# Attention kernel on one core: the second batch's score products in three-part stacks of 96 rows, filled by DMA

## The chip, the cores and the metric

One core of one Trainium2 chip. The metric is the device time of one execution in microseconds (us); lower is better.

## The reference, cut to what matters

The kernel computes two layers over x (32 batches of 256 nodes, 128 features): a graph convolution with small LSTMs, then Chebyshev-like mixing, four-head masked attention and an MLP. The change is in the attention scores:

```python
q = (x1 @ Wq).reshape(B, N, H, hd).transpose(0, 2, 1, 3)      # H = 4 heads of hd = 32
k = (x1 @ Wk).reshape(B, N, H, hd).transpose(0, 2, 1, 3)
scores = jnp.einsum('bhnd,bhmd->bhnm', q, k) / np.sqrt(hd).astype(np.float32)
scores = jnp.where(adjacency[None, None] > 0, scores, jnp.float32(-1000000000.0))
attn = jax.nn.softmax(scores, axis=-1)
```

## The kernel before

The attention stage takes two batches (512 nodes) as a unit, 16 units one after the other, from about 450 us to 824 us of the span. Q and K of a unit lie transposed in SBUF, the feature on the partition, each split into a high and a low float32r part; a score is the mask (identity times mask, in bf16) plus three products in one PSUM group: high by high, high by low and low by high. The products have 32 rows, one head each, and are issued in pairs of two heads, which lie on different rows of TensorE. A unit has four tiles of 128 queries, s = 0 and 1 of its first batch, s = 2 and 3 of its second; each tile's scores come in two halves of two heads. TensorE runs in program order through a fixed interleaving (`body`) of the scores, the transposes of the probabilities, the products with V, and the projections of the neighbouring units. ScalarE makes the high parts from PSUM and VectorE the low ones; the scores of a unit start right after its low part of K, and its second batch's scores come a good half unit later. The SyncE queue has no work in this stage.

Of the kernel before, what the change touches and what calls it, by code (L numbers as in the profile page):

```python
# [5 lines left out]
F32 = mybir.dt.float32  # L6
F32R = mybir.dt.float32r
# [7 lines left out]
P = 128  # L15
NB, T, D = 32, 256, 128
# [3 lines left out]
UW = UB * T  # L20
UNITS = NB // UB
# [5 lines left out]
HEADS, HD = 4, 32  # L27
HID = 256
SCALE = HD ** -0.5
MASKED = -(2.0 ** 100)  # L30
I, F, G, O = range(4)


LANES = 2
# [60 lines left out]
def build(nc, d, out):  # L95
    with ExitStack() as top:
        def sem(name):
            return top.enter_context(nc.semaphore(name))

        def count(name, per=1):  # L100
            return Count(sem(name), per)

        def sb(name, shape, dt=F32, ctx=top):
            return ctx.enter_context(nc.sbuf_tensor(name, shape, dt))
# [137 lines left out]
        with ExitStack() as ctx:  # L242
# [65 lines left out]
            with nc.Block() as block:  # L308
                @block.sync
                def _(sp):  # L310
                    def x_chunk(c):
                        tiles = slice(c * CHUNK, (c + 1) * CHUNK)
                        sp.dma_start(X[:, tiles, :], d["x"][:, tiles, :]).then_inc(x_loaded[c], 16)

                    sp.dma_start(adjT[:], d["adjT"]).then_inc(adjT_loaded, 16)
                    x_chunk(0)
                    sp.dma_start(adj_sb[:], d["adj"]).then_inc(adj_loaded, 16)
                    sp.dma_start(Wg[:], d["Wg"]).then_inc(gcn_loaded, 16)
                    sp.dma_start(bg0[:], d["bg0"].to_broadcast([P, D])).then_inc(gcn_loaded, 16)
                    sp.dma_start(cols[:], d["cols"]).then_inc(gcn_loaded, 16)  # L320
                    for c in range(1, CHUNKS):
                        x_chunk(c)
                    sp.dma_start(W_raw[:, 0, :], d["Wih"]).then_inc(weights_loaded, 16)
                    sp.dma_start(W_raw[:, 1, :], d["Whh"]).then_inc(weights_loaded, 16)
                    sp.dma_start(bias_raw[:], d["lstm_b"]).then_inc(weights_loaded, 16)
# [301 lines left out]
        with ExitStack() as ctx:  # L627
# [42 lines left out]
            with nc.Block() as block:  # L670
                @block.tensor
                def _(pe):
# [3 lines left out]

                    def step(L, n):
                        p, _, _, t = STEPS[n]
                        N = width(n)
                        pe.wait_ge(gate_act[L][O].sem, gate_act[L][O].done(0, n))  # L680
# [32 lines left out]
                @block.scalar  # L713
                def _(act):
                    for L in range(LANES):
                        tanh_made[L].start(act)
                        for g in range(4):
                            gate_act[L][g].start(act)
                    dst = {I: "gi", F: "gf", G: "gg", O: "go"}

                    def gates(L, n):
                        p, _, _, t = STEPS[n]
                        N = width(n)
                        act.wait_ge(cell_made[L].sem, cell_made[L].done(0, n))
                        act.wait_ge(h_made[L].sem, h_made[L].done(0, n))
                        for g in ((I, G, F, O) if t else (I, G, O)):
                            seen = recurrent(n + 1) if g == F else n + 1
                            if g == O:
                                act.wait_ge(h_lo[L].sem, h_lo[L].done(0, splits(n)))
                            act.wait_ge(gate_mm[L][g].sem, gate_mm[L][g].done(0, seen))  # L730
                            a = nc.scalar.activation(buf[dst[g]][:, L, 0:N], ps[:, 4 * L + g, 0:N],  # L731
                                                     ACT.Tanh if g == G else ACT.Sigmoid,
                                                     bias=bias[:, 4 * (p - 1) + g:4 * (p - 1) + g + 1])
                            a.then_inc(gate_act[L][g].sem, 1)

                    def tanh_cell(L, n):
                        N = width(n)
                        act.wait_ge(cell_made[L].sem, cell_made[L].done(0, n + 1))
                        nc.scalar.activation(buf["tc"][:, L, 0:N], buf["cell"][:, L, 0:N],  # L739
                                             ACT.Tanh).then_inc(tanh_made[L].sem, 1)  # L740

                    walk_steps(gates, tanh_cell)
# [201 lines left out]
        with ExitStack() as ctx:  # L944
# [11 lines left out]
            nm1 = sb("nm1", [P, 2, UT], F32, ctx)  # L956
            q = [sb(f"q_{n}", [P, UW], F32R, ctx) for n in ("hi", "lo")]
            k_ = [sb(f"k_{n}", [P, UW], F32R, ctx) for n in ("hi", "lo")]

            V3 = sb("V3", [P, 2, 3, UT, HEADS, HD + 1], BF16, ctx)  # L960
            zero = sb("zero", [P, HD], F32, ctx)
# [29 lines left out]
            q_lo = count("q_lo")  # L991
            k_hi = count("k_hi")
            k_lo = count("k_lo")
# [4 lines left out]
            s_half = count("s_half", UT)  # L998
            s_mm = count("s_mm", UT)
# [13 lines left out]
            x2T_mm = count("x2T_mm")  # L1013
            x2T_out = count("x2T_out")
            v_ones = sem("v_ones")
            PS_T, PS_O, PS_G = 4, 6, 7


            hid = sb("hid", [P, 2, 2, UW], F32, ctx)
            y3 = sb("y3", [P, 2, UT, D], F32, ctx)  # L1020
            z3 = sb("z3", [P, 2, UT, D], F32, ctx)
            res = sb("res", [P, 2, UT, D], F32, ctx)
# [32 lines left out]
            def scores(s):  # L1055
                return ps[:, 2 * (s % 2):2 * (s % 2) + 2, :].rearrange("p a (b c) -> p (a b) c", b=2)

            def head(j):

                return j // 2 + 2 * (j % 2)  # L1060

            with nc.Block() as block:
                @block.sync
                def _(sp):
                    for s in range(2):
                        stored[s].start(sp)
                    with sp.Fori(0, UNITS // 2) as g:
                        for s in range(2):
                            sp.wait_ge(res_made.sem, res_made.done(g * 2 + s))
                            sp.dma_start(out[:, bass.ds(g * (2 * UT) + s * UT, UT), :],  # L1070
                                         res[:, s, :, :]).then_inc(stored[s].sem, 16)
                    for s in range(2):
                        sp.wait_ge(stored[s].sem, stored[s].done(UNITS // 2 - 1))
# [104 lines left out]
                def _(act):  # L1178
# [40 lines left out]

                    def qkv(unit, par):  # L1220
                        act.wait_ge(q_mm.sem, q_mm.done(unit))
                        nc.scalar.activation(q[0][:], ps[:, 0, :], ACT.Copy, scale=SCALE).then_inc(q_hi.sem, 1)
                        act.wait_ge(k_mm.sem, k_mm.done(unit))
                        nc.scalar.activation(k_[0][:], ps[:, 1, :], ACT.Copy).then_inc(k_hi.sem, 1)
                        act.wait_ge(v_mm.sem, v_mm.done(unit))
                        act.wait_ge(o_mm.sem, o_mm.done(unit - 2))
                        nc.scalar.activation(V3[:, par, 0, :, :, 0:HD].rearrange("p a h c -> p (a h) c"),
                                             ps[:, PS_G, :].rearrange("p (a c) -> p a c", c=HD),
                                             ACT.Copy).then_inc(v_1.sem, 1)
# [47 lines left out]
                    normalise(0, 0, t1, z1)  # L1277
                    turn_x1(0, 0)
                    qkv(0, 0)
                    xp(1)  # L1280
                    exps(0, 0)
# [177 lines left out]
                def _(pe):  # L1459
# [60 lines left out]
                    def score(unit, s, half):  # L1520


                        if s == 0 and half == 0:
                            pe.wait_ge(q_lo.sem, q_lo.done(unit))
                            pe.wait_ge(k_lo.sem, k_lo.done(unit))
                        if half == 0:
                            pe.wait_ge(exp_made.sem, exp_made.done(unit, s - 1))
                        else:
                            pe.wait_ge(s_half.sem, s_half.done(unit, s + 1))
                        b, qt = divmod(s, 2)  # L1530
                        for bank in range(2):
                            nc.tensor.matmul(scores(s)[:, 2 * bank + half, :], identb[:], maskb[:, qt, :],  # L1532
                                             start=True, stop=False)
                        for n, (a, c) in enumerate(((0, 0), (0, 1), (1, 0))):
                            for bank in range(2):
                                j = 2 * bank + half
                                rows_h = slice(head(j) * HD, (head(j) + 1) * HD)
                                last = nc.tensor.matmul(scores(s)[:, j, :], q[a][rows_h, s * P:(s + 1) * P],  # L1538
                                                        k_[c][rows_h, b * T:(b + 1) * T], start=False, stop=n == 2)
                        last.then_inc((s_half if half == 0 else s_mm).sem, 1)  # L1540
# [150 lines left out]
```

## Time and profile before

| what | value |
|---|---|
| time, median of 3 (lowest to highest) | 906.0 us (904.9 to 907.33) |
| profiled execution | 906.09 us, its span 904.3 us, mean granted clock 0.966 |
| busy over the span: PE, PEld, DVE, ACT, POOL | 90%, 73%, 75%, 67%, 42% |
| start of one unit's second-batch masks to the next unit's (602.57 us to 625.70 us) | 23.1 us |
| end of the low part of K to the first score product of the second batch: first unit | 451.94 us to 459.88 us |
| the same, a middle unit | 612.83 us to 626.01 us |
| the same, last unit | 798.38 us to 805.38 us |
| making the low part of K | 680 ns, once a unit |

The span is from the first to the last instruction of the profiled execution. PE is TensorE's matmuls, PEld its weight loads, DVE VectorE, ACT ScalarE, POOL GpSimd, SP SyncE. In the timeline each line is a start, a duration from the first start to the last end, and a number of instructions; as matmuls overlap, the start of the next line tells more than the duration.

### The profile page before, as it was taken

To read this page: it belongs to the slowest core of one execution; us is meant where nothing else is said; L and a number is where in the kernel's file an instruction comes from. 1 tells how busy PE (TensorE), PEld (TensorE's weight loads), DVE (VectorE), ACT (ScalarE), POOL (GpSimd) and SP (SyncE) were. 2 spreads that over 40 slices of the span, in tenths; PEclk is the share of its full clock that TensorE was granted. 3 is DMA by queue.
4 is the path that set the end of the run, shared out by engine and by line. 5 is a ranking of instruction groups with operands and counts; after the bars stand their busy time and mean duration, and the time that the engine had idled before them with its cause. 6 is when DMAs were issued, how large, how long until landed. Compare 5 with 4: busy or idle time off the path is not lost.

```text
span 904.3 us, 19975 instructions
## 1 busy us (share of the span) xinstructions
PE 813.0 (90%) x7059; PEld 655.9 (73%) x7059; DVE 676.2 (75%) x1575; ACT 602.7 (67%) x1236; POOL 377.0 (42%) x441
## 2 busy tenths in 40 slices
PE   4999969899999989983499999999999999997993
PEld 4999957677788867763277777778787777775662
DVE  6799849977777776667167777777777777774996
ACT  1677759867566455544277777777777877765674
POOL 5378600000002230007233665656666666644776
PEclk9999989999999999997699999999999999998997
DMA  8000000000000000010000000000000000000112
GB/s 311 1 2 1 1 1 1 0 1 1 1 0 1 1 1 0 1 51 2 0 2 2 3 2 1 0 0 0 0 0 0 0 0 0 1 3 1 47 58 82
DMA packets 5814, 13.10 MB, mean 14 GB/s; under 512 B 897, under 2 KB 2049, under 8 KB 5505
## 3 DMA queue, kind: packets, MB, share of 16 engines
q1 hardware_dynamic: 5760, 12.41, 3.7%
q8 instruction: 31, 0.51, 0.2%
q14 instruction: 23, 0.18, 0.1%
HBM read 8.21 MB, written 4.19 MB: 14 GB/s over the span
## 4 chain that ended last, share of the span: by engine, by line
PE 14%; POOL 12%; issue 10%; DVE 8%; ACT 7%; POOLq 0%; DVEq 0%; ACTq 0%
PE ps L1565 2%; PE ps L1483 2%; PE ps L1504 2%; ACT prob L1235 2%; POOL z L1102 2%; POOL rs L1093 2%; PE ps L1538 2%; POOL X L1129 2%; POOL x L1104 2%; POOL V L1116 2%; ACT probT L1244 2%; ACT z L1216 2%; POOL V L1118 1%; DVE bn L1447 1%; DVE y L1443 1%
## 5 line engine op out<-in xcount | busy, mean ns | idle before, releaser
L687 PE MATMUL ps<-Hhi,WX 128*128 128x512 f32 (+2 forms) x460 | 153.3, 398 | 10.2 <-ACT go_l L731 5.6
L1235 ACT ACTIVATE prob<-ps,negmax 128x256 f32<-128x256 f32 x256 | 100.6, 488 | 24.1 <-DVE negmax L1361 24.0
L687 PEld LDWEIGHTS ps<-Hhi,WX 128*128 128x128 f32 x460 | 87.8, 191 | 35.4 <-ACT go_l L731 12.1
L731 ACT ACTIVATE l_room<-ps,bias 128x512 f32<-128x512 f32 (+2 forms) x98 | 66.0, 673 | 64.7 <-PE ps L687 62.6
L1369 DVE TENSOR_TENSOR probT<-ps,probT 128x512 f16<-128x512 f32 x128 | 82.4, 685 | 35.5 <-ACT probT L1244 35.5
L796 POOL TENSOR_TENSOR Hsum<-Hhi,Hlo 128x512 f32<-128x512 f32 x12 | 18.6, 1572 | 201.3 <-DVE Hlo L784 201.3
L1361 DVE TENSOR_REDUCE negmax<-ps 128x4 f32<-128x1024 f32 x64 | 78.1, 1220 | 23.2 <-PE ps L1538 22.4
L687 PE MATMUL ps<-Hlo,WX 128*128 128x512 f32 (+2 forms) x230 | 90.9, 395 | 0.0
L687 PE MATMUL ps<-hhi_l,WH 128*128 128x512 f32 (+2 forms) x256 | 75.2, 396 | 7.2 <-DVE hhi_l L782 7.2
L1565 PEld LDWEIGHTS ps<-V,probT 128*128 128x128 f16 x2560 | 70.9, 96 | 14.0 <-issue 9.1
L1565 PE MATMUL ps<-V,probT 128*128 128x33 bf16 x2560 | 76.1, 178 | 5.3 <-DVE probT L1369 4.3
L1244 ACT ACTIVATE probT<-ps 128x512 f16<-128x512 f32 x128 | 69.6, 605 | 4.9 <-PE ps L1549 4.9
L1549 PE MATMUL ps<-ident,prob 128*128 128x128 f32 x512 | 68.1, 276 | 0.6 <-ACT prob L1235 0.6
L774 DVE TENSOR_TENSOR go_l<-go_l,gg_l 128x512 f32<-128x512 f32 (+2 forms) x62 | 46.0, 741 | 22.9 <-ACT gg_l L739 22.2
L687 PEld LDWEIGHTS ps<-hhi_l,WH 128*128 128x128 f32 x256 | 48.4, 192 | 19.7 <-DVE hhi_l L782 11.0
L739 ACT ACTIVATE gg_l<-cell_l 128x512 f32<-128x512 f32 (+2 forms) x66 | 39.9, 625 | 29.4 <-DVE cell_l L763 29.0
L1549 PEld LDWEIGHTS ps<-ident,prob 128*128 128x128 f32 x512 | 55.6, 141 | 0.9 <-ACT prob L1235 0.9
L1090 POOL TENSOR_TENSOR ve<-mo,eps 128x4 f32<-128x4 f32 x32 | 6.5, 203 | 116.4 <-DVE mo L192 116.4
L1102 POOL TENSOR_TENSOR z<-z,l_room 128x512 f32<-128x512 f32 x32 | 40.7, 1271 | 33.1 <-ACT z L1216 33.1
L687 PEld LDWEIGHTS ps<-Hlo,WX 128*128 128x128 f32 x230 | 43.9, 191 | 8.5
L1532 PE MATMUL ps<-maskb,identb 128*128 128x256 bf16 x256 | 49.0, 273 | 0.9 <-issue 0.6
L1538 PE MATMUL ps<-k_hi,q_hi 32*128 32x256 f32 x256 | 49.2, 381 | 0.0
(198 smaller groups left out, 2167.5 us busy)
## 6 DMA issues: line engine op xcount, KB each, us to landing
X<-in_x SPq DMA_DIRECT2D x8, 512.0 KB, 7.9
out<-res SPq DMA_DIRECT2D x16, 256.0 KB, 2.0
W_raw<-in_Wih SPq DMA_DIRECT2D x1, 1024.0 KB, 12.0
W_raw<-in_Whh SPq DMA_DIRECT2D x1, 1024.0 KB, 13.2
l_room<-in_rows SPq DMA_DIRECT2D x1, 576.0 KB, 3.6
adjT<-in_adjT SPq DMA_DIRECT2D x1, 256.0 KB, 2.8
adj_sb<-in_adj SPq DMA_DIRECT2D x1, 256.0 KB, 4.3
l_room<-in_W SPq DMA_DIRECT2D x2, 128.0 KB, 3.3
```

What stands on the lines that cost most here:

```text
L687: return nc.tensor.matmul(ps[:, 4 * L + g, 0:N], W[:, w, p - 1, g * P:(g + 1) * P], v, start=start, stop=stop)
L731: a = nc.scalar.activation(buf[dst[g]][:, L, 0:N], ps[:, 4 * L + g, 0:N], ACT.Tanh if g == G else ACT.Sigmoid, bias=bias[:, 4 * (p - 1) + ...
L774: nc.vector.tensor_tensor(v["h32"], v["go"], v["tc"], ALU.mult).then_inc(h_made[L].sem, 1)
L1102: nc.gpsimd.tensor_tensor(z[:], z[:], row(gain), ALU.mult).then_inc(zg_made[n].sem, 1)
L1235: last = nc.scalar.activation(prob[:, s % 2, h, :], scores(s)[:, h, :], ACT.Exp, bias=negmax[:, s % 2, h:h + 1])
L1244: nc.scalar.activation(hi.rearrange("p a b -> p (a b)"), ps[:, PS_T + half, :], ACT.Copy).then_inc(pT_hi.sem, 1)
L1361: nc.vector.tensor_reduce(negmax[:, s % 2, :], scores(s), AX.X, ALU.max, negate=True).then_inc(max_made.sem, 1)
L1369: nc.vector.tensor_tensor(lo, ps[:, PS_T + half, :], hi, ALU.subtract).then_inc(pT_lo.sem, 1)
L1532: nc.tensor.matmul(scores(s)[:, 2 * bank + half, :], identb[:], maskb[:, qt, :], start=True, stop=False)
L1538: last = nc.tensor.matmul(scores(s)[:, j, :], q[a][rows_h, s * P:(s + 1) * P], k_[c][rows_h, b * T:(b + 1) * T], start=False, stop=n == 2)
L1549: last = nc.tensor.transpose(ps[:, PS_T + half, at:at + P], prob[:, s % 2, j, k * P:(k + 1) * P], ident)
L1565: last = nc.tensor.matmul(ps[:, PS_O, h * (HD + 1):(h + 1) * (HD + 1)], probT[:, s % 2, a, 2 * j + k, :], V3[:, par, c, s // 2 * 2 + k, h, :],
```

## The change

Two new tiles, QS and KS, hold for each head the three parts below one another in 96 rows: for Q high, high, low, and for K high, low, high. The sum over 96 rows is the sum of the three products. Only the second batch of each unit (tiles s = 2 and 3) uses them: each half of a tile's scores has two products of 96 rows in place of six of 32. The parts are moved to their rows by 24 DMAs per unit, of 32 rows by 1 KB each, issued by SyncE one after the other when the low parts of Q and K are made; TensorE waits for all 24 ahead of the second batch's first product, and ScalarE waits for them before it overwrites the high part of Q. The allocation of `hid` moves up, so that it lies over the two new tiles.

```diff
--- before.py
+++ after.py
@@ -29,6 +29,8 @@
 SCALE = HD ** -0.5
 MASKED = -(2.0 ** 100)
 I, F, G, O = range(4)
+STACKED = ((0, 0), (0, 1), (1, 0))
+STACK = len(STACKED)
 
 
 LANES = 2
@@ -956,6 +958,11 @@
             nm1 = sb("nm1", [P, 2, UT], F32, ctx)
             q = [sb(f"q_{n}", [P, UW], F32R, ctx) for n in ("hi", "lo")]
             k_ = [sb(f"k_{n}", [P, UW], F32R, ctx) for n in ("hi", "lo")]
+            stack_ctx = ctx.enter_context(ExitStack())
+            QS = sb("QS", [STACK * HD, HEADS, T], F32R, stack_ctx)
+            KS = sb("KS", [STACK * HD, HEADS, T], F32R, stack_ctx)
+            stack_ctx.close()
+            hid = sb("hid", [P, 2, 2, UW], F32, ctx)
 
             V3 = sb("V3", [P, 2, 3, UT, HEADS, HD + 1], BF16, ctx)
             zero = sb("zero", [P, HD], F32, ctx)
@@ -1013,10 +1020,10 @@
             x2T_mm = count("x2T_mm")
             x2T_out = count("x2T_out")
             v_ones = sem("v_ones")
+            stacked = count("stacked", 2 * STACK * HEADS * 16)
             PS_T, PS_O, PS_G = 4, 6, 7
 
 
-            hid = sb("hid", [P, 2, 2, UW], F32, ctx)
             y3 = sb("y3", [P, 2, UT, D], F32, ctx)
             z3 = sb("z3", [P, 2, UT, D], F32, ctx)
             res = sb("res", [P, 2, UT, D], F32, ctx)
@@ -1064,6 +1071,17 @@
                 def _(sp):
                     for s in range(2):
                         stored[s].start(sp)
+                    stacked.start(sp)
+                    with sp.Fori(0, UNITS) as unit:
+                        sp.wait_ge(q_lo.sem, q_lo.done(unit))
+                        sp.wait_ge(k_lo.sem, k_lo.done(unit))
+                        sp.wait_ge(s_mm.sem, s_mm.done(unit - 1))
+                        for h in range(HEADS):
+                            rows_h = slice(h * HD, (h + 1) * HD)
+                            for n, (a, c) in enumerate(STACKED):
+                                rows_n = slice(n * HD, (n + 1) * HD)
+                                sp.dma_start(QS[rows_n, h, :].bitcast(F32), q[a][rows_h, T:2 * T].bitcast(F32)).then_inc(stacked.sem, 16)
+                                sp.dma_start(KS[rows_n, h, :].bitcast(F32), k_[c][rows_h, T:2 * T].bitcast(F32)).then_inc(stacked.sem, 16)
                     with sp.Fori(0, UNITS // 2) as g:
                         for s in range(2):
                             sp.wait_ge(res_made.sem, res_made.done(g * 2 + s))
@@ -1219,6 +1237,7 @@
 
                     def qkv(unit, par):
                         act.wait_ge(q_mm.sem, q_mm.done(unit))
+                        act.wait_ge(stacked.sem, stacked.done(unit - 1))
                         nc.scalar.activation(q[0][:], ps[:, 0, :], ACT.Copy, scale=SCALE).then_inc(q_hi.sem, 1)
                         act.wait_ge(k_mm.sem, k_mm.done(unit))
                         nc.scalar.activation(k_[0][:], ps[:, 1, :], ACT.Copy).then_inc(k_hi.sem, 1)
@@ -1531,7 +1550,17 @@
                         for bank in range(2):
                             nc.tensor.matmul(scores(s)[:, 2 * bank + half, :], identb[:], maskb[:, qt, :],
                                              start=True, stop=False)
-                        for n, (a, c) in enumerate(((0, 0), (0, 1), (1, 0))):
+                        if s >= 2:
+                            if s == 2 and half == 0:
+                                pe.wait_ge(stacked.sem, stacked.done(unit))
+                            for bank in range(2):
+                                j = 2 * bank + half
+                                h = head(j)
+                                last = nc.tensor.matmul(scores(s)[:, j, :], QS[:, h, (s - 2) * P:(s - 1) * P],
+                                                        KS[:, h, :], start=False, stop=True)
+                            last.then_inc((s_half if half == 0 else s_mm).sem, 1)
+                            return
+                        for n, (a, c) in enumerate(STACKED):
                             for bank in range(2):
                                 j = 2 * bank + half
                                 rows_h = slice(head(j) * HD, (head(j) + 1) * HD)
```

## Rows read from the trace of the kernel before

**Rows 1.** The timeline of PE around one half of scores, and a stretch's busy times.
```profile
604.71 0.38 PE L1532 MATMUL ps<-maskb,identb 128*128 128x256 bf16 x2
605.02 0.39 PE L1538 MATMUL ps<-k_hi,q_hi 32*128 32x256 f32 x2
...
605.58 0.66 PE L1483 MATMUL ps<-ident,x 128*128 128x128 f32 x4
...
600.00:650.00 50.00, 49.32 (x670) 39.63 (x670) 38.63 (x97) 39.14 (x93) 29.70 (x34) 1.00 0.00 0
```

**Rows 2.** The timeline: a unit's low part of K, and its second batch's first product.
```profile
612.15 0.68 DVE L1349 TENSOR_TENSOR k_lo<-ps,k_hi 128x512 fp32r<-128x512 f32 x1
...
626.01 0.38 PE L1538 MATMUL ps<-k_hi,q_hi 32*128 32x256 f32 x2
```

**Rows 3.** SyncE's queue in the timeline (start, duration), and the page's DMA issues (us to landing).
```profile
404.36 0.91 SPq L835 DMA_DIRECT2D l_room<-in_W  x2
...
out<-res SPq DMA_DIRECT2D x16, 256.0 KB, 2.0
```

## The prediction

> Where the change acts TensorE sets the pace: it is busy for 49.3 of 50 us at the full clock, and every other engine has at least a fifth of its time idle [rows 1]. So what is taken off TensorE's queue shortens the stage.
>
> A half of scores spends 0.56 us on its six 32-row products, which run two heads side by side [rows 1]. Two products of 96 rows cannot run side by side. I price them by the pair of masks, which has as many columns and takes 0.31 us at most [rows 1]: that saves 0.25 us or somewhat more, as no change of row groups is left inside the half, say 0.33. With four such halves in a unit and 16 units, it is 1.3 us a unit and 21 us in all.
>
> Against it stand the 24 DMAs. SyncE issues two in 0.91 us, so one about every 0.47, and landing takes about 2.0 us from the issue [rows 3]. 23 times 0.47 plus 2.0 is 12.8 us, with semaphores 12.9. A middle unit leaves 13.2 us between the low part of K and the second batch's first product [rows 2]. The saving shortens the unit, but it falls in the part outside this interval, so in the middle units the DMAs land just in time. The first unit leaves 7.9 us and the last 7.0 us, by the table; they stall for about 5 and 6 us. The sum is 21 - 11 = 10 us saved.
>
> The strongest way to the other side: the issue of a DMA between partitions takes 0.6 us in place of 0.47; then the stack is ready 16 us after the low part of K, TensorE waits for about 3 us in each unit and the time is near 940 us.
>
> If the issues take less, 0.35 us for these small transfers, only the ends stall a little, and the time is 887 us. I predict 895 us, with a range of 883 to 918 us; the chances are 0.66 for faster by over 0.3%, 0.09 for within 0.3% and 0.25 for slower.

## The result and the profile after

| | before | changed |
|---|---|---|
| time, median | 905.54 us | 1030.51 us (1029.73 to 1031.84) |
| ratio to before | | 1.1378, 95% interval 1.1356 to 1.14 |
| span of the profiled execution | 904.3 us | 1029.2 us |
| mean granted clock over the span | 0.966 | 0.889 |
| low part of K of one middle unit to the next unit's | 23.2 us | 30.6 us |

The change costs 125 us. Each run below is compared with the kernel before as measured beside it: 907.51 us for the first four runs and 907.9 us for the last two. The page of the changed kernel names the place at once: its lines of busy time and clock over the span, one group of part 5 with the idle time in front of it, and the DMA issues.

```profile
PE 816.2 (79%) x6803; PEld 673.3 (65%) x6803; DVE 679.7 (66%) x1575; ACT 608.1 (59%) x1236; POOL 376.9 (37%) x441
...
PEclk9999999999999999678888988888888888886998
...
L1559 PE MATMUL ps<-KS,QS 96*128 96x256 f32 x128 | 40.7, 409 | 127.9 <-DMA KS<-k_hi 127.9
...
QS<-q_hi SPq DMA_DIRECT2D x128, 32.0 KB, 1.9
KS<-k_hi SPq DMA_DIRECT2D x128, 32.0 KB, 1.8
```

TensorE is idle for 127.9 us in front of the 96-row products, and what ends the idle time is always the DMA that fills KS. That is one wait in each of the 16 units: 9.3 us in the first, 8.3 to 8.5 us in the next three, 7.5 us in each of the ten from the fifth to the fourteenth, 7.9 us in the fifteenth and 10.3 us in the last. A middle one in the timeline: the low part of K, then SyncE's queue (only its first two issues and its last), then TensorE, which answers to [rows 1] and [rows 2].

```profile
635.14 0.68 DVE L1368 TENSOR_TENSOR k_lo<-ps,k_hi 128x512 fp32r<-128x512 f32 x1
```

```profile
636.00 0.51 SPq L1083 DMA_DIRECT2D QS<-q_hi  x1
636.55 0.58 SPq L1084 DMA_DIRECT2D KS<-k_hi  x1
...
650.51 0.59 SPq L1084 DMA_DIRECT2D KS<-k_hi  x1
```

```profile
644.47 0.38 PE L1551 MATMUL ps<-maskb,identb 128*128 128x256 bf16 x2
652.38 0.80 PE L1559 MATMUL ps<-KS,QS 96*128 96x256 f32 x2 [7.52 <-DMA KS<-k_hi]
...
657.40 0.38 PE L1551 MATMUL ps<-maskb,identb 128*128 128x256 bf16 x2
657.54 0.49 PE L1559 MATMUL ps<-KS,QS 96*128 96x256 f32 x2
657.87 1.05 PE L1523 MATMUL ps<-l_room,oT 128*128 128x128 f32 x8
```

The 24 issues lie 0.63 us apart, not 0.47 as in [rows 3], the last begins 14.5 us after the first, and landing takes 1.8 us more. So the stack is ready 16.3 us after the first issue and 16.5 us after the low part of K (635.82 us). TensorE ran the masks of the half at 644.47 us and then stood in front of their first product: its own work between the low part of K and this point is about 9 us, and the other 7.5 us are idle.

The six units that wait for longer (the first four and the last two) each have one issue that takes 1.0 to 1.6 us in place of 0.59, and the ten units with 7.5 us have none. This is the one of the last unit; what makes such an issue long is left open:

```profile
913.61 1.49 SPq L1083 DMA_DIRECT2D QS<-q_hi  x1
```

The stretches of the same unit show the second effect (length, busy us of each engine, then the granted clock):

```profile
636.00:644.80 8.80, 8.80 (x102) 6.86 (x100) 5.94 (x13) 6.01 (x15) 7.42 (x6) 1.00 0.19 45
644.80:652.30 7.50, 0.06 (x1) 0.00 (x0) 2.40 (x11) 3.73 (x10) 3.95 (x5) 0.64 0.21 52
652.30:654.60 2.30, 2.22 (x10) 2.08 (x10) 0.00 (x0) 0.47 (x1) 0.00 (x0) 0.50 0.00 0
654.60:657.40 2.80, 2.80 (x50) 2.71 (x49) 1.61 (x3) 0.50 (x2) 0.00 (x0) 0.54 0.00 0
657.40:659.30 1.90, 1.90 (x19) 1.86 (x17) 1.63 (x3) 1.90 (x6) 0.00 (x0) 1.00 0.00 0
```

While TensorE idles, its granted clock falls to the lower level (1.2 of 2.4 GHz), and nearly all of the first 5 us of work after the wait run there. At the full clock a half of scores with 96-row products takes 0.47 us, from the masks at 657.40 to the next operation at 657.87; before it took 0.87 us, from 604.71 to 605.58 [rows 1].

What the prediction took from [rows 2] was a wrong line. The product at 626.01 us belongs to the unit's fourth tile. This is the second batch's first product in the timeline of the kernel before, which is followed by the transpose of `o_sb`, as `body` has it:

```profile
621.49 0.38 PE L1532 MATMUL ps<-maskb,identb 128*128 128x256 bf16 x2
621.80 0.38 PE L1538 MATMUL ps<-k_hi,q_hi 32*128 32x256 f32 x2
...
622.35 0.66 PE L1483 MATMUL ps<-ident,o_sb 128*128 128x128 f32 x4
```

From the end of the low part of K (612.83 us) it is 9.0 us to this product, not 13.2. The row of the table ahead of the prediction that gives 626.01 us for a middle unit is wrong in the same way, and so is the description of 602.57 and 625.70 us as the second batch's first masks (they are the fourth tile's). The second batch's scores begin 9.0 us into a unit of 23.2 us, and so not a good half unit after the low part of K. The period of 23.1 us and the rows of the first and the last unit stand.

### The profile page after: what moved, and what is told of

The parts are those of the page before. It is cut to its first block, busy times and chain, and to the rows that moved or that the text cites. A ratio compares the mean times of both kernels' runs of the same rounds, so it can differ in the third digit from the quotient of the medians.

```text
span 1029.2 us, 19957 instructions
## 1 busy us (share of the span) xinstructions
PE 816.2 (79%) x6803; PEld 673.3 (65%) x6803; DVE 679.7 (66%) x1575; ACT 608.1 (59%) x1236; POOL 376.9 (37%) x441
## 4 chain that ended last, share of the span: by engine, by line
SPq 22%; PE 16%; DVE 6%; issue 6%; ACT 5%; DMA 3%; POOL 1%; DVEq 0%; POOLq 0%; ACTq 0%
SPq L1083 11%; SPq L1084 10%; PE ps L1594 4%; PE ps L1502 3%; DMA KS<-k_hi 3%; PE ps L1559 3%; PE ps L1578 2%; ACT prob L1254 2%; PE ps L1523 1%; PE ps L1551 1%; ACT probT L1263 1%; DVE bn L1466 1%; DVE k_lo L1368 1%; DVE y L1462 1%; ACT q_hi L1241 1%
## 5 line engine op out<-in xcount | busy, mean ns | idle before, releaser
L1559 PE MATMUL ps<-KS,QS 96*128 96x256 f32 x128 | 40.7, 409 | 127.9 <-DMA KS<-k_hi 127.9
L1559 PEld LDWEIGHTS ps<-KS,QS 96*128 96x128 f32 x128 | 26.6, 258 | 133.8 <-DMA KS<-k_hi 132.3
L689 PEld LDWEIGHTS ps<-Hhi,WX 128*128 128x128 f32 x460 | 87.3, 190 | 35.3 <-ACT go_l L733 12.2
L1594 PE MATMUL ps<-V,probT 128*128 128x33 bf16 x2560 | 78.2, 182 | 4.2 <-DVE probT L1388 2.8
L1594 PEld LDWEIGHTS ps<-V,probT 128*128 128x128 f16 x2560 | 73.1, 99 | 11.9 <-issue 8.1
L1578 PE MATMUL ps<-ident,prob 128*128 128x128 f32 x512 | 78.6, 304 | 0.6 <-ACT prob L1254 0.6
L1578 PEld LDWEIGHTS ps<-ident,prob 128*128 128x128 f32 x512 | 65.7, 159 | 0.9 <-ACT prob L1254 0.9
L776 DVE TENSOR_TENSOR go_l<-go_l,gg_l 128x512 f32<-128x512 f32 (+2 forms) x62 | 46.0, 742 | 22.7 <-ACT gg_l L741 22.0
L1212 ACT ACTIVATE oT<-ps 128x512 f32<-128x512 f32 x16 | 9.6, 597 | 82.8 <-PE ps L1502 82.8
L1551 PE MATMUL ps<-maskb,identb 128*128 128x256 bf16 x256 | 53.4, 293 | 0.9 <-issue 0.6
```

The source lines that it names most:

```text
L689: return nc.tensor.matmul(ps[:, 4 * L + g, 0:N], W[:, w, p - 1, g * P:(g + 1) * P], v, start=start, stop=stop)
L1559: last = nc.tensor.matmul(scores(s)[:, j, :], QS[:, h, (s - 2) * P:(s - 1) * P], KS[:, h, :], start=False, stop=True)
L1578: last = nc.tensor.transpose(ps[:, PS_T + half, at:at + P], prob[:, s % 2, j, k * P:(k + 1) * P], ident)
L1594: last = nc.tensor.matmul(ps[:, PS_O, h * (HD + 1):(h + 1) * (HD + 1)], probT[:, s % 2, a, 2 * j + k, :], V3[:, par, c, s // 2 * 2 + k, h, :],
```

## The experiments

The theory: TensorE waits for a chain of 24 issues, one after the other, that is longer than the work it has in the meantime. The rivals: the traffic itself slows the engines; the 96-row products are slow; a fixed latency rather than the number of issues makes the wait. A further question was where the 1.6 us a unit went that the products save.

### The DMAs alone

The diffs of this section are shortened; three dots stand for lines left out.

```diff
-                        if s >= 2:
+                        if False:            # 32-row products for all tiles
...
+                    pe.wait_ge(stacked.sem, stacked.done(UNITS - 1))
                     hidden(0, 0)
```

> All 24 DMAs of each unit are issued as in the changed kernel, and ScalarE still waits for them ahead of the high part of Q, but TensorE computes all scores with the 32-row products of before and waits for the DMAs only once, ahead of the MLP. Theory A: the DMAs (16.4 us from the low part of K) end 5 us before ScalarE wants to overwrite the parts, nothing waits for them, so 906 us within 3 us. Rival C (the traffic between partitions or the semaphore updates slow the engines down): each unit is longer than 23.1 us and the time above 912 us, with longer VectorE and ScalarE instructions in the trace.

Measured: 907.97 us, ratio 0.9999 (0.9971 to 1.0026). The 200 us from 500 on, with the DMAs and before (the last two columns are the DMA engines' share and GB/s):

```profile
500.00:700.00 200.00, 197.21 (x2644) 158.57 (x2643) 155.76 (x401) 158.03 (x373) 119.06 (x128) 1.00 0.14 35
```

```profile
500.00:700.00 200.00, 197.17 (x2640) 158.22 (x2637) 154.80 (x393) 157.22 (x371) 121.13 (x129) 1.00 0.00 0
```

The same 384 DMAs cost nothing when TensorE doesn't wait for them inside the stage; ScalarE's wait ahead of each high part of Q was still there and didn't lengthen the unit, which stays at 23.2 us. The rival of the traffic falls.

### Twelve DMAs a unit in place of 24

```diff
+                    for h in range(HEADS):               # unit 0 only, semaphore ks_filled
+                        for n, (a, c) in enumerate(STACKED):
+                            sp.dma_start(KS[...], k_[c][...]).then_inc(ks_filled, 16)
                     with sp.Fori(0, UNITS) as unit:
...
-                                sp.dma_start(KS[...], k_[c][...]).then_inc(stacked.sem, 16)
```

> KS is filled once, in the first unit, and every later unit keeps it, so the second batch's scores of units 1 to 15 use the first unit's K; QS is filled in each unit, with 12 DMAs in place of 24, and TensorE waits for them. Theory A (number of issues times 0.633 us, plus 1.8 us landing): the stack is ready 11 x 0.633 + 1.83 + 0.05 = 8.8 us after the low part of K; the middle units leave 9.0 us and the last 7.0, so the waits of the middle units fall from 7.5 us to under 0.5 us, the last waits 2 us, the first 9 us (it has 24): about 893 us, 888 to 900. Rival D (a fixed latency of the stack rather than the number of issues holds TensorE, for example late semaphores or a slow landing when many are in flight): waits fall by less than half, 3 to 7 us a unit remain, and the time is over 950 us.

Measured: 916.38 us, ratio 1.012 (1.0078 to 1.0161). TensorE's waits for the DMAs are 8.8 us in the first unit, 2.8 us in the last, four of 0.4 to 1.7 us between, 15.4 us in all in place of 127.9. A middle unit, the last issue in SyncE's queue and TensorE's first stacked half:

```profile
652.30 0.59 SPq L1089 DMA_DIRECT2D QS<-q_lo  x1
```

```profile
653.90 0.38 PE L1558 MATMUL ps<-maskb,identb 128*128 128x256 bf16 x2
654.17 0.51 PE L1567 MATMUL ps<-KS,QS 96*128 96x256 f32 x2
```

The last DMA lands at 652.30 + 1.83 = 654.13 us and the product starts at 654.17 us: from the low part of K (ended at 645.24 us) this is 8.9 us in place of 16.5. So the wait follows the number of issues, as expected, and the rival of a fixed latency falls. But the time is 916 us, outside the expected 888 to 900. The units take 23.2 us (the low parts of K lie 644.56 - 621.36 = 23.2 us apart), as before: the saving of 1.6 us a unit isn't there.

### The products alone

```diff
-                    with sp.Fori(0, UNITS) as unit:
+                    for unit in range(1):
...
-                        act.wait_ge(stacked.sem, stacked.done(unit - 1))
+                        act.wait_ge(stacked.sem, stacked.done(-1 if isinstance(unit, int) and unit == 0 else 0))
...
-                                pe.wait_ge(stacked.sem, stacked.done(unit))
+                                pe.wait_ge(stacked.sem, stacked.done(0))
```

> The stacks are filled once, with the first unit's 24 DMAs, and every later unit multiplies with that same data: so the second batch's scores of units 1 to 15 are the first unit's. The 96-row products, the masks and all other work are as in the changed kernel; no DMA and no wait after the first unit. Theory A (the loss is the wait for 24 DMAs issued one after the other, the products themselves save time): the first unit still waits 9 us, each of the other units takes about 1.6 us less than the 23.1 us of before (four halves, 0.47 us in place of 0.87 at the full clock), so about 21.5 us a unit and 906 + 9 - 25 = 890 us; between 885 and 896. Theory B (the 96-row products are themselves no faster, as they do not run side by side): 906 to 915 us. The granted clock of the middle units is 1.00 again under A.

Measured: 911.38 us, ratio 1.0073 (1.0044 to 1.0102), so neither theory was borne out whole. The time is too slow for theory A and lies in theory B's range, but B's reason is not what happens: at the full clock the half takes 603.30 - 602.84 = 0.46 us in place of 0.87, as A has it.

```profile
602.84 0.38 PE L1551 MATMUL ps<-maskb,identb 128*128 128x256 bf16 x2
602.97 0.49 PE L1559 MATMUL ps<-KS,QS 96*128 96x256 f32 x2
603.30 0.60 PE L1502 MATMUL ps<-ident,o_sb 128*128 128x128 f32 x4
```

What it saves comes back as waits of TensorE for VectorE and ScalarE. The waits between 500 and 800 us, of this kernel and then of the one before:

```profile
PE ps L1594 <- DVE probT L1388: 9.3, 13, 0.8
PE ps L1523 <- ACT oT L1212: 7.6, 13, 0.7
PE ps L1594 <- DVE y L1405: 6.0, 12, 0.5
```

```profile
PE ps L1504 <- ACT oT L1194: 3.6, 13, 0.3
```

It is 22.9 us over 13 units in place of 3.6, or 1.5 us more in each, about the saving of 1.6 us. And ScalarE's timeline is that of before, shifted by 4.6 us: its first layer norm's `z` (which waits for POOL's moments) and the copy of `oT` behind it, here and before.

```profile
606.12 1.65 ACT L1234 ACTIVATE z<-t,nm,rs 128x128 f32<-128x128 f32 x4 [0.87 <-POOL nm L1114]
607.67 0.57 ACT L1212 ACTIVATE oT<-ps 128x512 f32<-128x512 f32 x1
```

```profile
601.53 1.65 ACT L1216 ACTIVATE z<-t,nm,rs 128x128 f32<-128x128 f32 x4 [0.89 <-POOL nm L1096]
603.09 0.57 ACT L1194 ACTIVATE oT<-ps 128x512 f32<-128x512 f32 x1
```

### The clock kept up during the wait

```diff
+                        if s == 2 and half == 0:
+                            for _ in range(66):
+                                nc.tensor.matmul(scores(s)[:, half, :], identb[:], maskb[:, qt, :],
+                                                 start=True, stop=True)
```

> The changed kernel with 66 more matmuls (identity times mask, 256 columns, into the scores' own PSUM region, which the real mask product then overwrites) ahead of the second batch's first half, about 7.1 us of work in the 7.5 us in which TensorE waits in a middle unit. The output is that of the changed kernel. Theory E (the products' saving of about 1.6 us a unit is eaten by the halved clock in the 5 us after each wait): the stretch from the wait's end to the next low part of K falls from 14.2 to about 12.6 us, the middle units from 30.6 to 29.0 us, the time from 1030 to about 1007 us, 1003 to 1012; in the first and last unit a gap of 2 to 3 us remains. Rival F (that stretch is set by the other engines' chain, the clock costs nothing): the units stay at 30.6 us and the time at 1030 us.

Measured: 1007.59 us, ratio to before 1.1125 (1.1079 to 1.117). The unit takes 28.8 us (659.02 - 630.25), with the clock at 1.00:

```profile
639.59 7.37 PE L1553 MATMUL ps<-maskb,identb 128*128 128x256 bf16 x66
646.79 0.38 PE L1556 MATMUL ps<-maskb,identb 128*128 128x256 bf16 x2
647.47 0.51 PE L1564 MATMUL ps<-KS,QS 96*128 96x256 f32 x2 [0.30 <-DMA KS<-k_hi]
647.82 0.60 PE L1503 MATMUL ps<-ident,o_sb 128*128 128x128 f32 x4
```

So the lower clock costs 1.8 us in a middle unit and 23 us in all, as theory E has it (it is less than 1.8 us a unit in the first four, where waits of 1.7 to 2.3 us were left). From the stack's first product to the end of the next low part of K it is 12.2 us here and 14.0 us without the fillers.

### The other chain made shorter, with and without the stacked products

Two kernels, the products alone (with eight probing DMAs in SyncE's queue after the first unit's 24) and the kernel before, each with:

```diff
-                        for k in range(UT):
+                        if n == 0:
+                            last = nc.scalar.activation(z[:], src[:], ACT.Identity,
+                                                        bias=nm1[:, 0, 0:1], scale=rs1[:, 0, 0:1])
+                        for k in range(UT if n else 0):
```

> As the kernel with the products alone (stacks filled once, later units use the first unit's), and in addition ScalarE makes the first layer norm's z of a unit in one instruction of 512 columns in place of four of 128, with the first tile's mean and deviation for all four, so about 0.6 us in place of 1.65 us; after the first unit's 24 DMAs the SyncE queue also issues eight others of four shapes into room that is not in use yet (32 rows x 1 KB, 16 rows x 512 B and 128 rows x 1 KB between partitions, 32 rows x 1 KB from HBM, two of each), to read what one issue costs. Theory G (the unit has two chains of equal length, TensorE's queue, and one through POOL's moments, ScalarE's z and the copy of oT, VectorE's low part of the probabilities; cutting TensorE's alone gave nothing): the unit falls from 23.2 to 22.1 to 22.4 us and the time from 911 to about 898 us, 893 to 902. Rival H (the four waits of TensorE, 1.8 us a unit, come from something else, for example the pace of the 96-row products or of the row maxima): the time stays at 911 us, 908 to 914. Issue: if its cost is fixed, all four shapes take 0.59 us and their starts lie 0.63 us apart; if it goes with rows or bytes, the small ones take half or less.

> The kernel before, without stacks and DMAs, with the same shortened z of the first layer norm (one instruction with the first tile's moments for all four). Theory G: TensorE's queue still holds 22.9 us of work in a unit of 23.2, so at most 0.3 us a unit is won: 901 to 906 us, so the short z is worth far less here than with the stacked products. Rival H (TensorE's queue was never the limit and that chain alone sets the unit): the unit falls by 1 us here too and the time to about 891 us.

Measured: with the stacked products 899.44 us (ratio to before 0.9912, 0.9876 to 0.9948), with the old ones 897.08 us (0.9872, 0.9828 to 0.9916). The unit is 22.4 us with stacked products and 22.7 us with the old ones, from 23.2 in both. The old products with the short `z` (50 us of a middle stretch), and what TensorE still waits for with the stacked ones, 500 to 800 us:

```profile
600.00:650.00 50.00, 50.00 (x674) 40.61 (x673) 40.70 (x108) 37.91 (x87) 28.49 (x33) 1.00 0.00 0
```

```profile
PE ps L1610 <- DVE probT L1404: 9.3, 13, 0.8
PE ps L1610 <- DVE y L1421: 5.9, 12, 0.5
```

With the stacked products the time falls as theory G has it. With the old ones it came out between the two theories: 0.5 us a unit are won, not 0.3 or less and not 1.0. So before, the chain through `z` sets the unit at 23.2 us, and TensorE's queue holds 22.7 us, close behind. With `z` short, TensorE is the limit of the old products: the chain that ended last consists of TensorE's matmuls alone from 600 to 640 us. Stacked ones are then worth 0.3 us a unit. That the chain through VectorE's `probT` and `y` stops them at 22.4 us is read from these waits and was not tried by itself. As a whole the kernel with stacks is not the faster one, as its first unit still waits for 24 DMAs.

The eight probing DMAs in SyncE's queue, by target and source: 32 rows x 1 KB (two), 16 rows x 512 B (two), 128 rows x 1 KB (two), then from HBM:

```profile
464.23 0.59 SPq L1089 DMA_DIRECT2D y<-ident  x1
...
465.50 0.59 SPq L1091 DMA_DIRECT2D y<-ident  x1
...
466.76 0.59 SPq L1093 DMA_DIRECT2D y<-ident  x1
467.40 0.60 SPq L1094 DMA_DIRECT2D z<-ident  x1
468.04 0.59 SPq L1095 DMA_DIRECT2D z<-in_adj  x1
468.67 0.43 SPq L1096 DMA_DIRECT2D z<-in_adj  x1
```

Between partitions the starts lie 0.63 to 0.64 us apart for all three shapes, and landing takes 1.7 us for 8 KB, 1.8 us for 32 KB and 2.1 us for 128 KB. Only the last, from HBM behind another from HBM, takes 0.43 us.

## Why the prediction was wrong

The forecast was 895 us, with a range of 883 to 918 us, and the kernel took 1030.5 us. The step that failed first is the overlap: the 24 DMAs were to land just in time in the middle units, with no wait, and TensorE waits for them for 7.5 us or more in every one. The main cause of the measured outcome is one wait per unit: TensorE stands still for 127.9 us in all until 24 DMAs, issued one after the other, have landed, and this comes back in each of the 16 units. Three runs isolate it. With the same 384 DMAs but the old products, and no wait of TensorE for them inside the stage, the kernel took 907.97 us (ratio 0.9999, interval 0.9971 to 1.0026). With 12 of the 24 DMAs in each unit (the stack of K filled once, so later units use the first unit's K) it took 916.4 us and the waits fell from 127.9 to 15.4 us. With the stacked products but no DMAs after the first unit (later units use the first unit's stacks) it took 911.4 us.

- **The price of an issue** was taken from loads out of HBM, 0.47 us, as an estimate for transfers between partitions. They take 0.63 us, so the stack is ready 16.5 us after the low part of K in place of 12.9: 3.6 us of the wait of 7.5 us. In another run the 0.63 us stayed the same for 16 rows of 512 B, 32 rows of 1 KB and 128 rows of 1 KB, so smaller transfers would not have helped and fewer would. The forecast did name this as its strongest way to the other side, with 0.6 us an issue, but priced it at 940 us, as it still counted on 13.2 us of time at hand.
- **The time at hand in a middle unit** was read from the wrong line, and this is the larger error: it was taken as the 13.2 us from the low part of K to a product that belongs to the unit's fourth tile. The second batch's first product starts 4.2 us sooner, at 621.8 and not 626.0 us, so 9.0 us are at hand. Many lines of the timeline look the same here; only the operation that follows (the transpose of `o_sb`) tells which half it is. 16.5 less 9.0 us is the wait of 7.5 us that the middle units show. With 9.0 us even the forecast's own 12.9 us would have given, by estimate, about 4 us of wait a unit (12.9 less 9.0) and a slower kernel.
- **The first and the last unit** were forecast to wait 5 and 6 us. They waited 9.3 and 10.3 us. Most of the difference, 3.6 us in each, is the price of the issue again, and the rest is one issue in each of them that took 1.28 and 1.49 us. The window itself had been read correctly for both.
- **What the products save** was forecast as 0.33 us a half. At the full clock it is 0.40 us (0.47 in place of 0.87 us with the masks): the products take 0.33 us in place of 0.56, and the pair of masks in front of them 0.14 us in place of 0.31. That is 1.6 us of TensorE's time in a unit. The Trainium skill's page "TensorE: Matmul & The Clock Gate", in the section "Wait — 56ns, not 53.3ns?", gives back-to-back starts of N over 2.4 GHz plus about 2.5 ns; for 256 columns this makes an estimate of 109 ns. The trace agrees within a tenth on the average of a half, four matmuls in 0.47 us or 117 ns each, though not pair by pair (0.14 and 0.33 us).
- **That TensorE sets the pace** was the step behind the whole gain, and it failed. It was read from 49.3 busy us of 50. With the stacked products and no DMAs behind them the middle units still took 23.2 us: TensorE's new idle time was 1.5 us more a unit, waiting for VectorE and ScalarE. A second chain was just as long: GpSimd's moments of the layer norm, ScalarE's scaled input `z` of that norm and the copy of the attention output `oT` behind it, then VectorE's low part of the probabilities and its sum `y`. When `z` was made in one instruction in place of four (with the first tile's moments for all four), the units fell to 22.7 us with the old products (TensorE busy 50.0 of 50 us) and to 22.4 us with the stacked ones. So with free DMAs the forecast gain of 21 us is worth nothing in the middle units, and some 0.3 us a unit (5 us in all, an estimate from 22.7 less 22.4 over 16 units) with the other chain shortened. That `z` and `oT` lie on the chain is shown by this run; the rest of it is read from the waits.
- **The clock** was not in the sum. In the wait the granted clock falls to 0.50 (the lower of its two levels, 1.2 of 2.4 GHz) and stays at 0.50 to 0.54 for 5 us of work after it. With filler matmuls in the wait the clock stayed at 1.00, the unit took 28.8 in place of 30.6 us and the kernel 1007.6 us: the lower clock costs 1.8 us in a middle unit and 23 us of the 125 in all.

The sum as it is: from the low part of K to the second batch's first product 16.6 us (before 9.0), and from there to the next low part 14.0 us (before 14.2), so 30.6 in place of 23.2 us a unit. The second term shows almost no gain because two effects cancel: it is 12.2 us with the clock kept up, 2.0 us less than before, and the lower clock takes 1.8 us of it back. So behind a wait, when the other engines have had time to get ahead, what the products save does come through. The 15 steps from one low part of K to the next then give 461.7 in place of 346.5 us, 115 us; most of the rest is the last unit, with its wait of 10.3 us.

The Trainium skill's page "DMA: Bandwidth & Descriptors", under "Rules for kernel authors", says that many small transfers should be coalesced and that those under 64 KB mostly pay overhead. The trace agrees: in one run 8, 32 and 128 KB between partitions landed in 1.7, 1.8 and 2.1 us at the same 0.63 us an issue, and in the changed kernel the packets of the queue took 8.3% of the 16 engines' span while TensorE waited 127.9 us.

## What to carry to other kernels

Count a group of DMAs by the number of issues times the distance of their starts for that pair of memories, plus one landing, and hold it against the time between the last producer and the first consumer, found by matching the instructions around both with the program and not by the look of one line. A busy share of 98.6% doesn't prove that an engine is the limit: follow one unit's chain through the other engines, or shorten the engine's work without its side effects and see whether the period moves. And where a wait of several us is put on TensorE in each unit, add what the work behind it loses at half the clock: here 1.8 us behind a wait of 7.5 us.

## What the runs showed of the hardware

- The issue of a DMA between partitions holds SyncE's queue for 0.59 us, 0.63 us from start to start, whether it moves 8, 32 or 128 KB. A second one in a row from HBM took 0.43 us, and the kernel's own loads from HBM took 0.91 us for two; why is left open. Six of the 384 issues of the changed kernel took 1.0 to 1.6 us, and this is left open too.
- 384 such DMAs, at 35 GB/s while the units run, left the busy times of all engines within 2% and the time within 0.3%.
- After an idle time of 7.5 us TensorE's granted clock was at 0.50 for the first 2.3 us of work and 0.54 in the next 2.8 us, then at 1.00. Matmuls of no use in the idle time kept it at 1.00.
- A pair of masks (128 rows) followed by 96-row products takes 0.14 us up to the next start, and 0.31 us where 32-row products follow. In front of the 32-row products the weight load too starts 0.21 us after the masks' loads end, and in front of the 96-row ones 0.01 us after. That the change of row groups is the reason was not tried by itself.
